# One-core transformer layer with routed experts: other places for the early loads, the tile count, the expert-number loads and the last additions

## The diff under test

Four things change. The loads of x from the fourth piece on, of the first two expert weights and of `wD` stood between the small transfer of block 0 and that of block 1; now each block of the first group issues its small transfer first, and behind it two pieces of x, and from the third block on a piece of the weights. The tile count is 71 in place of 72, and all loops over tiles end there. The first 24 expert numbers are loaded into TensorE's registers inside the epilogue of the sweep, behind a wait for the table and ahead of a wait for the column sums; the next 24 at tile 2 in place of ahead of the tiles. For the last two groups the experts' rows are added first and the shared expert's result second, and the output's store waits for both.

```diff
 def expert_tiles(T):
-    return -(-((K * T + E * (P - 1)) // P) // 8) * 8
+    return (K * T + E * (P - 1)) // P
...
 # SyncE
                     for n in range(BPG):
                         if ahead or n < BPG - 1:
                             load_mrow(BPG * g + n + 1, (n + 1) % 2)
+                        if old == 0:
+                            for i in (2 * n + 3, 2 * n + 4):
+                                if i < XC:
+                                    load_x(i)
+                        if old == 0 and n >= 2:
+                            load_weights(n - 2)
+                        if old == 0 and n == 3:
+                            eng.dma_start(wD[:, :, :], wffn[:, E:E + NS, 4 * P:6 * P]).then_inc(s_wD, 16)
...
                 def prologue():
                     eng.wait_ge(s_pad, 1)
                     load_mrow(0, 0)
-                    for i in range(3, XC):
-                        load_x(i)
-                    load_weights(0)
-                    load_weights(1)
-                    eng.dma_start(wD[:, :, :], wffn[:, E:E + NS, 4 * P:6 * P]).then_inc(s_wD, 16)
...
                 for g in range(NG):
                     eng.wait_ge(s_cb, g + 1)
+                    if g >= NG - 2:
+                        eng.wait_ge(s_acc, g + 1)
...
 # TensorE
                     gate_up(7)
+                    eng.wait_ge(s_tab, 1)
+                    experts_of(0)
                     eng.wait_ge(s_cs, 1)
...
-                    if 8 * q + m == NER + 1 and 2 * NER < NTS:
-                        experts_of(2)
+                    if 8 * q + m in (2, NER + 1):
+                        experts_of((8 * q + m) // NER + 1)
...
-                eng.wait_ge(s_tab, 1)
-                experts_of(0)
-                experts_of(1)
                 rows_T(0, 0, 0)
...
 # VectorE
                 def accumulate(g):
                     eng.wait_ge(s_yd, NS * (g + 1))
+                    if g >= NG - 2:
+                        eng.wait_ge(s_cb, g + 1)
...
                 def combined(g):
                     eng.wait_ge(s_yy, g + 1)
-                    eng.wait_ge(s_acc, max(g, GA - 1) + 1)
+                    if g < NG - 2:
+                        eng.wait_ge(s_acc, max(g, GA - 1) + 1)
...
-                turn_of = [max(5 * g // 4 + 3, 2 * (g - GA) + 3) for g in range(NG)]
+                turn_of = [max(5 * g // 4 + 3, 2 * (g - GA) + 3) for g in range(NG - 2)] + [NS * (NG - GA) - 1] * 2
                 for n in range(NS * (NG - GA)):
                     hidden_of(NS * GA + n)
-                    if n % 2 and n > 1:
+                    if n % 2 and 1 < n < NS * (NG - GA) - 1:
                         accumulate(GA + (n - 3) // 2)
...
+                accumulate(NG - 2)
                 accumulate(NG - 1)
-                for g in range(NG):
-                    if turn_of[g] >= NS * (NG - GA):
-                        combined(g)
```

More of the change, by code:

```diff
@@ L135, in layer @@
         tile_e, tile_w = sb("tile_e", [P, NTS]), sb("tile_w", [P, NTS])
-        tile_ei, tile_row = sb("tile_ei", [P, NTS + 2], I32), sb("tile_row", [P, NTS], I32)
+        tile_ei, tile_row = sb("tile_ei", [P, NTS + 2], I32), sb("tile_row", [P, NTS + 1], I32)
         dest = sb("dest", [P, 8], I32)
@@ L276, in sweep_tiles, with eight @@
         def sweep_tiles(eng, tile, begin=None):
-            def eight(q, first, last):
+            def eight(q):
                 if begin:
                     begin(q)
[L281 to L284, removed]
+                for m in range(min(8, NTS - 8 * q)):
+                    tile(q, m)
+            for q in range(-(-NTS // 8)):
+                eight(q)
         def later(q, m, d):
@@ L382, in rows_of, with load_rows @@
                         load_rows_of(q)
-                def load_rows(q8, m8, first, last):
+                def load_rows(q8, m8):
                     t, q, m = later(q8, m8, 0)
@@ L401, in _ @@
                 for m in range(8):
-                    eng.wait_ge(s_ysc[m], 16 * (NTS // 8))
+                    eng.wait_ge(s_ysc[m], 16 * len(range(m, NTS, 8)))
                 for g in range(NY):
@@ L527, in _, with rows_out @@
                 sweep(eng, step, prologue, epilogue)
-                def rows_out(q8, m8, first, last):
+                def rows_out(q8, m8):
                     t, q, m = later(q8, m8, 0)
@@ L802, in down, with experts_of @@
                     mm.then_inc(s_yd, 1)
+                NER = 24
+                expert_regs = [eng.alloc_register(f"expert_{m}") for m in range(2 * NER)]
+                def experts_of(n):
+                    eng.load(expert_regs[NER * (n % 2):NER * (n % 2) + NER], tile_ei[0:1, bass.ds(NER * n, NER)])
                 def epilogue():
@@ L861, in _ @@
                 sweep(eng, step, prologue, epilogue)
[L863 to L868, removed]
                 def weights(e, a, c0, c1):
@@ L903, in tile_down, with tile @@
                             lambda b: weights(e, b, 4 * P, 6 * P), True, True).then_inc(s_d1, 1)
-                def tile(q, m, first, last):
-                    if not (last and m >= 6):
+                def tile(q, m):
+                    if 8 * q + m + 2 < NTS:
                         rows_T(*later(q, m, 2))
-                    if not (last and m == 7):
+                    if 8 * q + m + 1 < NTS:
                         tile_gate_up(*later(q, m, 1))
-                    if 8 * q + m == NER + 1 and 2 * NER < NTS:
-                        experts_of(2)
+                    if 8 * q + m in (2, NER + 1):
+                        experts_of((8 * q + m) // NER + 1)
                     hidden_T(*later(q, m, 0))
-                    if not (first and m == 0):
+                    if 8 * q + m:
                         tile_down(*later(q, m, -1))
-                eng.wait_ge(s_tab, 1)
-                experts_of(0)
-                experts_of(1)
                 rows_T(0, 0, 0)
@@ L925, in _ @@
                 gate_up(NS * GA)
-                tile_down(NTS - 1, NTS // 8 - 1, 7)
+                tile_down(*later(0, NTS - 1, 0))
                 eng.wait_ge(s_y1, NTS)
@@ L1139, in _ @@
                 sweep_tiles(eng, tile)
-                scaled(NTS - 1, NTS // 8 - 1, 7)
+                scaled(*later(0, NTS - 1, 0))
                 for i in range(NS * GA, NS * NG):
@@ L1415, in tile_places @@
                 def tile_places():
+                    eng.memset(tile_row[:, NTS:NTS + 1], 0)
                     chain(eng.memset(tile_ei[:, :], 0))
                     eng.wait_ge(s_tb, 1)
-                    chain(eng.tensor_scalar(tile_row[:, :], ps[:, BANK_B, 64 + NTS:64 + 2 * NTS], 1.0 * E * REGION, None, ALU.min))
+                    chain(eng.tensor_scalar(tile_row[:, 0:NTS], ps[:, BANK_B, 64 + NTS:64 + 2 * NTS], 1.0 * E * REGION, None, ALU.min))
                     chain(eng.tensor_scalar(tile_ei[:, 0:NTS], ps[:, BANK_B, 64:64 + NTS], 1.0 * (E - 1), None, ALU.min))
```

## The program it belongs to

```python
def reference(...):                      # hidden: (4, 1024, 256) f32
    x = hidden
    x = x + attn(layernorm(x))           # 16 heads of 16, causal window of 64 keys
    x = x + ffn(layernorm(x))
    return x

def ffn(x):                              # 4096 tokens of 256
    logits = xf @ gate_w.T + lb_bias     # 8 experts
    scores = sigmoid(logits)
    topw, topi = top_k(scores, 2)
    topw = topw / (topw.sum(-1) + 1e-8)
    for e in range(8):
        sel = (topi == e).any(-1)
        wmean = (topw * (topi == e)).sum() / max((topi == e).sum(), 1)
        y = silu(xf @ gate[e].T) * (xf @ up[e].T) @ down[e].T
        out = out + where(sel, y * wmean, 0)
    return out + mlp(xf, shared_gate, shared_up, shared_down)   # 256 hidden units
```

## Baseline

| | before |
|---|---|
| median of three runs | 547.63 us |
| the profiled execution's own time | 547.16 us |
| its span in the trace | 544.8 us |
| TensorE busy (matmul) | 504.4 us, 93% |
| VectorE busy | 407.3 us, 75% |
| ScalarE busy | 332.1 us, 61% |
| GpSimd busy | 225.1 us, 41% |
| share of TensorE in the chain that ended last | 74% |
| share of VectorE, of DMA, of issue in it | 14%, 5%, 3% |

### Its profile

One profiled execution on the slowest core, in us unless ns is written; L12 is line 12 of the kernel. 1 busy time (PEld: TensorE's weight loads), 2 busy tenths in 40 slices (PEclk: granted clock), 3 DMA queues, 4 the chain that ended last, 5 costly groups with the idle time before them and its releaser, 6 DMA issues.

```text
span 544.8 us, 16330 instructions
## 1 busy us (share of the span) xinstructions
PE 504.4 (93%) x5573; PEld 424.2 (78%) x5573; DVE 407.3 (75%) x1271; ACT 332.1 (61%) x764; POOL 225.1 (41%) x419
## 2 busy tenths in 40 slices
PE   6759899999999999999999987896998999999997
PEld 4546687777777777777777765785998999999996
DVE  6536769889988988988988877773676777763665
ACT  3547677687677767867767643231687787872111
POOL 5100101224524523532542354870366565763760
PEclk8879999999999999999999998989899999999999
DMA  6430010131232132132111213586666565636993
GB/s 214 142 130 3 3 41 4 40 91 51 85 100 77 55 105 90 34 100 90 35 72 62 72 43 137 182 254 188 221 180 186 151 185 170 194 117 237 399 398 126
DMA packets 42751, 69.00 MB, mean 127 GB/s; under 512 B 9772, under 2 KB 28847, under 8 KB 42672
## 3 DMA queue, kind: packets, MB, share of 16 engines
q1 hardware_dynamic: 34128, 43.30, 24.9%
q0 software_dynamic: 6528, 17.31, 9.1%
q10 hardware_dynamic: 2016, 7.34, 4.0%
HBM read 36.53 MB, written 32.19 MB: 126 GB/s over the span
## 4 chain that ended last, share of the span: by engine, by line
PE 74%; DVE 14%; DMA 5%; issue 3%; SPq 2%; ACT 1%; POOL 1%; POOLq 0%; DVEq 0%; ACTq 0%
PE ps L549 40%; PE ps L608 6%; PE ps L638 5%; PE ps L800 5%; DMA shift<-negs 4%; DVE rmax L1176 4%; PE ps L619 4%; PE ps L877 3%; PE ps L603 2%; PE ps L624 2%; PE ps L647 2%; DVE xs L1209 2%; PE ps L560 2%; PE ps L894 2%; DVE stats L1155 1%
## 5 line engine op out<-in xcount | busy, mean ns | idle before, releaser
L493 POOL DMA_INDIRECT z_slots<-z,slot x64 | 64.2, 1004 | 125.7 <-PE ps L608 105.4
L549 PE MATMUL ps<-wF,wA 128*128 x648 | 105.3, 305 | 0.8 <-DVE wA L1503 0.8
L534 POOL DMA_INDIRECT y_rows<-vm,dest x72 | 70.4, 978 | 54.2 <-issue 30.4
L1176 DVE TRANSPOSE_TENSOR_REDUCE rmax<-ps 128x32 f32<-128x1024 f32 x64 | 79.7, 1245 | 17.1 <-PE ps L608 16.6
L549 PEld LDWEIGHTS ps<-wF,wA 128*128 128x128 f32 x648 | 87.5, 191 | 2.6 <-issue 1.4
L979 ACT ACTIVATE probs<-ps 128x1024 f32<-128x1024 f32 x64 | 65.6, 1025 | 36.4 <-PE ps L624 34.8
L549 PE MATMUL ps<-yT,wA 128*128 128x256 f32 x384 | 70.9, 314 | 1.5 <-DVE yT L1149 1.5
L608 PE MATMUL ps<-bd,kT 64*128 64x256 f32 x512 | 67.1, 382 | 0.0
L549 PEld LDWEIGHTS ps<-yT,wA 128*128 128x128 f32 x384 | 55.6, 204 | 4.7 <-issue 2.1
L608 PEld LDWEIGHTS ps<-bd,kT 64*128 64x128 f32 x512 | 50.3, 193 | 5.4
L1503 DVE TENSOR_TENSOR wA<-ps,wA 128x256 fp32r<-128x256 f32 x72 | 30.5, 425 | 23.7 <-ACT wA L1101 23.7
(11 more groups left out here) (193 smaller groups left out, 1140.8 us busy)
## 6 DMA issues: line engine op xcount, KB each, us to landing
z<-z_slots SPq DMA_DIRECT2D x72, 136.0 KB
zT_scratch<-zT SPq DMA_DIRECT2D x16, 512.0 KB
bd<-y_rows SPq DMA_DIRECT2D x8, 512.0 KB, 10.3
out<-xs SPq DMA_DIRECT2D x16, 256.0 KB, 7.6
wraw_of<-wffn SPq DMA_DIRECT2D x10, 384.0 KB, 3.8
xs<-x SPq DMA_DIRECT2D x7, 512.0 KB, 5.6
wA<-zT_scratch ACTq DMA_DIRECT2D x7, 512.0 KB, 5.2
shift<-negs SPq DMA_DIRECT2D x128, 2.0 KB
```

What stands on the lines that cost most here:

```text
L493: eng.indirect_dma_start(z_slots, bass.IndirectOffsetOnAxis(ap=slot[:, c, j, t:t + 1], axis=0), z[:, c, t, :], None, bounds_check=E * REGI ...
L534: eng.indirect_dma_start(y_rows, bass.IndirectOffsetOnAxis(ap=dest[:, m:m + 1], axis=0), yo[:, m, :], None, bounds_check=K * T - 1, oob_is ...
L549: mm = eng.matmul(out, lhsT(a), rhs(b), start=start and n == 0, stop=stop and n == 2, skip_group_check=skip)
L1176: eng.tensor_reduce(rmax[:, n % 2, 0:32], S[n % 2].rearrange("p a (c q) -> p (a c) q", q=32), AX.X, ALU.max, apply_transpose=True).then_in ...
```

## On the chip

The kernel now needs 2.1% less time.

The changed kernel takes 535.48 us (median of 10 runs, 531.73 to 538.34) against 546.68 us of the kernel before on the same chip (median of 10 runs). The ratio is 0.9793, with a 95% interval of 0.9765 to 0.9821: 11.3 us less (9.8 to 12.8), where 8.7 us had been forecast.

What follows compares the result with a forecast made beforehand. TensorE was taken to bound the kernel nearly throughout; gains of 5.3 (start), 1.2 (register loads), 1.5 (one tile less) and 0.7 us (end addition) sum to 8.7 us, giving 539.0 us, range 536.5 to 543.0.

Steps and rivals of the forecast that it cites:

- the transfer was late because it stood behind the large loads: Start: second row-maxima transfer, behind eight large loads, takes 7.07 us; ahead of them about 1.5 us, removing nearly 5.8 us wait.
- the loads in portions hardly hold up the small transfers: First group: large loads in portions of about 1 MB per block may delay the next two or three small transfers by tenths.
- Net gain: 5.3 us: Start: gain from nearly removing TensorE's 5.8 us wait for the second small transfer, after some tenths of later delays.
- The register loads: Before the tiles: one of two loads falls into the column sums' wait, the other is paid at tile 2; 1.2 us gained.
- One tile less, 1.5 us: Tile loop: 72 tiles take 106 us with TensorE busy for 103.73, so one tile less is worth 106/72, or 1.5 us.
- the addition moved ahead of the end, 0.7 us: Kernel end: the second of two additions in a row moves ahead of TensorE's last matmuls, saving 0.7 us.
- The way in which it could have become slower: First group: spread loads delay all four blocks' small transfers, four times 5.8 us, ending near 561 us; chance of slower 0.03.

## Review

### Why the prediction was too small

The time fell by 11.3 us and not by the 8.7 us forecast, and came out at 535.48 us, 1 us under the forecast range of 536.5 to 543.0. The main cause of the gain is the order of the loads in the first group: with the eight large loads moved behind the small transfers, and nothing else changed, the kernel before went from 547.25 to 538.22 us, a gain of 9.1 us (7.3 to 10.9). Most of it is TensorE's wait for one 2 KB transfer: 5.8 us before, 0.5 us in the changed kernel. Of the 2.6 us by which the forecast was too small, 1.5 us are shown below; the rest stays open.

**Right: the transfer was late because it stood behind the large loads, and lands within about 1.5 us without them.** It landed 7.07 us after its issue before and 1.58 us after, and TensorE's wait fell from 5.77 to 0.46 us. With the loads put back into the changed kernel, a wait of 6.1 us returned, and the kernel took 542.15 us. The Trainium skill, "DMA: Bandwidth & Descriptors", section "Queues, rings and completion order", says that each DMA engine consumes one issuer's descriptors in ring order; the trace agrees, with 7.07 against 1.58 us.

**Right: the loads in portions hardly hold up the small transfers.** The prediction took off 0.5 us for what is left of the wait and for later delays. The traced wait at the second transfer is 0.46 us, and TensorE waited for no later small transfer of the first group at all.

**Wrong: "Net gain: 5.3 us" for the start.** The step that failed is the price of a wait. It was taken as its length, 5.8 us less 0.5, and the clock of the work behind it was put at nothing, though half clock stood in the profile before from 29.9 to 36.7 us. TensorE's granted clock fell to 0.50 (1.2 GHz) in the 5.77 us of standing still and stayed there behind the wait: the work up to the next block's scores took 4.73 us, and 3.25 us with the loads moved. That the idle time did it, and not the transfers or the work, is shown by a run that left the transfer late and gave TensorE 80 matmuls whose result is not used to do in the wait: behind the wait that work took 3.25 us at full clock, and the whole kernel was faster by 3.4 us (1.8 to 5.0), of which this work explains 1.5 us. The Trainium skill, "TensorE: Matmul & The Clock Gate", section "HAM oscillation — how this bites in real kernels", describes the same: waits for a DMA let the clock fall, and the work behind them starts slow. This trace agrees, with 0.58 granted behind the wait and 4.74 us of busy time in place of 3.21.

From the scores of block 0 to those of block 4 the traces show 8.3 us less than before: 5.3 us of wait, 1.5 us of half clock behind it, and 1.5 us of half clock ahead of it, from 23 to 26.5 us. The last 1.5 us cannot be put down to the change: of the six kernels traced (the kernel before, the changed one, and four variants), five have a low stretch behind the 1.8 us wait for the first transfer, also the two others with the loads behind, and only the changed kernel's has none. With that stretch in them, those two take about 20.5 us from block 0 to block 4, where the changed kernel takes 18.4 and the kernel before 26.7. Nor can the 1.5 us ahead of block 0: only the trace of before has a low clock there, at 9 to 13 us, and the five other traces show the same instructions at full clock.

**The register loads: 1.2 us forecast, not settled.** The forecast let one of the two loads vanish in the wait for the column sums. It did not vanish whole: in both traces with a load there, that wait is 1.8 to 1.9 us long, and 1.1 to 1.3 us in the four others. It also left out half clock behind the stall. The traces show 2.4 us of stall gone, 1.3 us of half clock behind it gone (6.2 us against 4.9 us for the first four tiles), 1.7 us paid at tile 2 where a load of 1.2 us had been reckoned, and 0.7 us more of wait, which makes 1.3 us; in the changed kernel's trace half clock behind the longer wait took some of that back, in the other it did not. With these loads put back the changed kernel took 536.23 us in place of 535.48, too little to tell any of this from nothing.

**One tile less, 1.5 us, and the addition moved ahead of the end, 0.7 us: borne out by the traces.** From the sixth tile's row transposes to the first `down` behind the tiles, the three traced kernels with 71 tiles take 105.3 to 105.5 us, and the three with 72 take 106.9 to 107.0 us. From there to the end, the three with the addition moved take 49.8 to 49.9 us, and the three others 50.4 to 50.5 us. No run changed either of these two parts alone.

**What stays open.** The parts don't add up: the loads alone gained 9.1 us, the other three together 5.6 us (3.7 to 7.5, forecast 3.4), and all four 11.3 us. Their sum of 14.7 is larger than 11.3 by about as much as the three intervals allow. The mean granted clock differs between the kernels' runs (median 0.976 to 0.981 for before, 0.981 with the loads put back, 0.987 with the loads alone, 0.988 with all), and the low stretches later in the kernel stand in other places from trace to trace; which of the parts decides on those was not tried. At the one mean clock that runs of both share, 0.981, the changed kernel took 538.34 us (one run) and the kernel before 545.03 to 546.36 us (seven runs): some 7 us of the gain are there at equal clock, and the rest comes with the higher clock of the changed kernel's other runs, 0.984 to 0.997. How much of that rest the change itself brings about is not shown.

**The way in which it could have become slower**, delays of the small transfer in all four blocks, did not come about: in the changed kernel's trace the transfers behind a portion of large loads all landed before TensorE came to them.

### What to carry to other kernels

A small transfer that the busiest engine waits for belongs ahead of large loads in its queue; loads that nobody needs soon can be put behind it in portions, one for each step. A wait of TensorE can cost more than its length, here 1.5 us of low clock behind a wait of 5.8 us, so look at the granted clock of the stretch behind each long wait before putting a price on its removal. A run that fills the wait with matmuls whose result nobody reads tells the two apart.

### What the hardware showed that was not expected

Eighty additional matmuls, whose result nobody reads, made the kernel faster by 3.4 us (1.8 to 5.0). TensorE went into the work behind the wait at full clock, which is 1.5 us of it; where the rest comes from is not shown. And waits much shorter than the 5.8 us one were followed by half clock as well: in all four traces with the 2.4 us stall ahead of the tiles (the clock fell to 0.5 from 0.9 to 1.7 us behind its end, and the first four tiles took 6.1 to 6.2 us), in neither of the two without it (4.9 us). A short wait was not always followed by it: the 2.0 us that were left of the filled wait had full clock behind them.
